# Two attention and expert tiles on one core: PSUM banks of tile 0's first attention and of tile 1's last stage

## The edit

In tile 0, the four score steps S0 of the first attention get banks 0, 1, 5 and 6 in place of 0 and 1 by turns, and the four PT0 get 2, 3, 7 and 5 in place of 2 and 3 by turns. In tile 1's last stage h1 goes round four banks (5, 6, 3, 1) in place of three, and y1 round three (7, 2, 4) in place of two. The aT transposes of tile 0 move from bank 5 to bank 0. The waits that named a bank by number take it from `banks_of` now, and ScalarE's wait before tile 1's k1 is on tile 0's S1 step `LAST_S1` (3), the same step as before. All four order strings are new; each has the same steps of the same streams as before, merged otherwise.

```diff
+LAST_S1 = 3
...
-MERGE = ("000010000000000000000000000000100000010000011000110100100111011011212120211111112121202112121222"
...
+MERGE = ("000000000010000000000000001000001000010001000000011110101100010101112122210111211112122211122222"
...
     if name == "S0":
-        return [j % 2]
+        return [j % 2] if t else [(0, 1, 5, 6)[j]]
     if name == "PT0":
-        return [2 + j % 2]
+        return [2 + j % 2] if t else [(2, 3, 7, 5)[j]]
...
     if name == "aT":
-        return [0] if t else [5]
+        return [0]
     if name == "h1":
 
-        return [(5, 6, 3)[j % 3]] if t else [5 + j % 2]
+        return [(5, 6, 3, 1)[j % 4]] if t else [5 + j % 2]
     if name == "y1":
-        return [(7, 2)[j // C1 % 2] if t else 7] if j % C1 == C1 - 1 else []
+        return [(7, 2, 4)[j // C1 % 3] if t else 7] if j % C1 == C1 - 1 else []
...
-                    wait_emptied(pe, 2 + j % 2, "PT0", j, t)
+                    wait_emptied(pe, banks_of("PT0", j, t)[0], "PT0", j, t)
...
-                    wait_full(act, 1, "S1" if t else "S0", SUBS - 1, 1 - t)
+                    if t:
+                        wait_full(act, 1, "S1", LAST_S1, 0)
+                    else:
+                        wait_full(act, banks_of("S0", SUBS - 1, 1)[0], "S0", SUBS - 1, 1)
...
+                    b = banks_of("S0", j, t)[0]
                     act.wait_ge(max_done[t], j + 1)
...
-                    ins.then_inc(free[j % 2], 1)
+                    ins.then_inc(free[b], 1)
...
-                    row_max(j % 2, "S0", j, t)
+                    row_max(banks_of("S0", j, t)[0], "S0", j, t)
```

More of the change, by code:

```diff
@@ L209 @@
[L209 to L215, removed]
@@ L218 @@
[L218 to L224, removed]
@@ L227 @@
[L227 to L233, removed]
+MERGE = ("000000000010000000000000001000001000010001000000011110101100010101112122210111211112122211122222"
+         "111122222221221222122222222121262222212222221222221222222012121122022001213301300333603033333103"
+         "323033033363010000363303333303033033303333030330033331333003333333033031033330310301441304444414"
+         "144444444441441014444444144414404400144414444444444441414144444444144414441441444114414444444441"
+         "444144444444444444444414441444444444444444414444441414441444444411444155515541541155455555555555"
+         "555555555555555555555555555555555555555555555555555555555555555455555555555555555555555455555555"
+         "5555555555555555555555555555555555555555555555555")
@@ new lines @@
+MERGE_VECTOR = ("000000000000000000000001000000010001000000110000000110111110000102111112211121121201212122111222"
+         "221021122212222122212222222221122221222221212211222221222222121202220212210313013101333030033333"
+         "303330300333033333003333033363043331333033163000030333333000303033334333300330333330114446114044"
+         "444440041444044444414414141444444444444144441444414444414444444141444414441444114144444444144444"
+         "444441444144444444440144144444444444445444444414444114441444444141414141555451454555555555555555"
+         "555555555555555555555556555555555555555555555555555555555555555545555555555555555455555551555555"
+         "5555555555555555555555555555555555555555555555555")
@@ new lines @@
+MERGE_SCALAR = ("000000000000000000100000000000001000000000100110001110011001101101101111122121212112122212212212"
+         "221112222122222022222222222121112222221222212221221122121221120210031002201102233223330300133333"
+         "333320300333303033033333303000333033030333033033330333030330033333030100614463134344410164443346"
+         "444310444041143441444444431414044444444444414444444144141444444441411441444114144441444444144444"
+         "414444444444444444444444444441444441444141444141444444444441444415151515155515554555555555555555"
+         "445455555555555555555555455555555455555555555555555555555555555555555555455545555555555555555555"
+         "5555555555555555555555555555455555555555555555555")
@@ new lines @@
+MERGE_GPSIMD = ("000200001000000000000000210010000101000000101001000010010001100111101120221022211212221111102221"
+         "122222212211221112221212222024221222223122122222202112013222222211222211023333333013332233103332"
+         "003333113303034144303303434004033333333330333344333004344004000014434434301344330343403444334034"
+         "304310001141644461441434314444434444444444414444144443641441164444144144404444414444444444414444"
+         "444141441415144444044401444444115444444051444444514451441445444441455551455555555555555445555555"
+         "555555555555455555545555555055554555155555505554554555455151555555555555555555555155555555555555"
+         "5555551555555555555555555555515555555555555555555")
@@ L895, in _ @@
                     if t and j == 0:
-                        wait_full(act, 1, "S0", SUBS - 1, 0)
+                        wait_full(act, banks_of("S0", SUBS - 1, 0)[0], "S0", SUBS - 1, 0)
                     copy_out(b, kp[:, j, :], name, j, t)
                 elif name == "k1":
-                    wait_full(act, 1, "S1" if t else "S0", SUBS - 1, 1 - t)
+                    if t:
+                        wait_full(act, 1, "S1", LAST_S1, 0)
+                    else:
+                        wait_full(act, banks_of("S0", SUBS - 1, 1)[0], "S0", SUBS - 1, 1)
                     wait_full(act, 0, name, j, t)
@@ L931, in _ @@
                         cols = slice(SEQ * h, SEQ * h + SEQ)
-                        ins = act.activation(ex0[:, j, cols], BANK[j % 2][:, cols], ACT.Exp,
+                        ins = act.activation(ex0[:, j, cols], BANK[b][:, cols], ACT.Exp,
                                              bias=mx0[t][:, j, h:h + 1], accum_out=sm0[t][:, j, h:h + 1])
-                    ins.then_inc(free[j % 2], 1)
+                    ins.then_inc(free[b], 1)
                 elif name == "exp1":
                     if j == 0:
-                        wait_full(act, 3, "PT1" if t else "PT0", SUBS - 1, 1 - t)
+                        last = "PT1" if t else "PT0"
+                        wait_full(act, banks_of(last, SUBS - 1, 1 - t)[0], last, SUBS - 1, 1 - t)
                     act.wait_ge(max_done[t], SUBS + 2 * j + 1)
@@ L1102, in _ @@
                 elif name == "exp0":
-                    row_max(j % 2, "S0", j, t)
+                    row_max(banks_of("S0", j, t)[0], "S0", j, t)
                 elif name == "exp1":
                     if j == 0:
-                        wait_full(dve, 3, "PT1" if t else "PT0", SUBS - 1, 1 - t)
+                        last = "PT1" if t else "PT0"
+                        wait_full(dve, banks_of(last, SUBS - 1, 1 - t)[0], last, SUBS - 1, 1 - t)
                     for half in range(2):
@@ L1114, in _ @@
                 elif name == "norm0":
-                    wait_emptied(dve, j % 2, "S0", j, t)
+                    wait_emptied(dve, banks_of("S0", j, t)[0], "S0", j, t)
                     dve.reciprocal(ri[t][:, j, :], sm0[t][:, j, :]).then_inc(inv_done[t], 1)
```

## The program it belongs to

```python
x = x + L0_xattn(layernorm(x), ctx)       # 8 heads of 64, sequences of 64 tokens
x = x + L0_ffn(layernorm(x))              # 16 experts, top 4: rms norm, h = t @ w1 + b1,
                                          # min(h, 7) * sigmoid(1.702 h) * 8, @ w2 + b2, weighted
x = x + L1_xattn(layernorm(x), ctx, ctx)  # 16 heads of 8
x = x + L1_ffn(layernorm(x))              # 8 experts, top 2 of a softmax: silu(x @ W1[e]) @ W2[e], weighted
# (the last line is y = L1_ffn(...), added to x)
```

## Where the time went without the edit

| | |
|---|---|
| median of 3 runs | 283.32 us (282.77 to 308.38) |
| profiled execution, its own time | 285.15 us |
| its span, slowest core | 283.6 us (cores 278.2 to 283.6) |
| PE busy | 265.4 us, 94% |
| DVE busy | 216.0 us, 76% |
| ACT busy | 201.1 us, 71% |
| POOL busy | 148.5 us, 52% |
| chain that ended last | PE 65%, DVE 11%, ACT 10%, issue 7%, DMA 3%, POOL 3% |

### Profiler output for the unedited kernel

How to read it: one execution, slowest core, us unless ns; L and a number is a source line. 1 busy time by engine, 2 the same in 40 slices (tenths; PEclk the granted TensorE clock), 3 DMA queues, 4 the chain that set the end, 5 groups by cost and what they waited for, 6 DMA issues and landing times.

```text
span 283.6 us, 6376 instructions; the slowest of 8 cores (278.2 to 283.6 us)
## 1 busy us (share of the span) xinstructions
PE 265.4 (94%) x1773; PEld 194.3 (69%) x1773; DVE 216.0 (76%) x555; ACT 201.1 (71%) x478; POOL 148.5 (52%) x123
## 2 busy tenths in 40 slices
PE   7998898999999997799999899999999899799995
PEld 3742474547788774568897686668887687576775
DVE  0526878798778998999988867987667876378785
ACT  2576959999856955877949758899867358576760
POOL 2135036695565734615346150797667338698850
PEclk9999999999999999999999889999999999999999
DMA  5999300000000000000000000020110000901001
GB/s 156 273 341 328 159 0 2 0 5 1 0 2 0 5 0 2 1 0 2 3 1 2 0 0 3 3 76 37 39 39 3 0 2 2 235 25 40 0 0 39
DMA packets 3985, 12.99 MB, mean 46 GB/s; under 512 B 464, under 2 KB 864, under 8 KB 3440
## 3 DMA queue, kind: packets, MB, share of 16 engines
q1 hardware_dynamic: 3952, 12.59, 14.4%
HBM read 12.03 MB, written 0.56 MB: 44 GB/s over the span
## 4 chain that ended last, share of the span: by engine, by line
PE 65%; DVE 11%; ACT 10%; issue 7%; DMA 3%; POOL 3%; DVEq 1%; ACTq 0%; POOLq 0%; SPq 0%
PE ps L593 8%; PE ps L594 7%; PE ps L597 7%; PE ps L747 6%; PE ps L861 4%; ACT ex L932 3%; PE ps L846 3%; PE ps L849 3%; PE ps L847 3%; PE ps L797 3%; PE ps L786 3%; PE ps L650 2%; DVE x_at L1217 2%; PE ps L777 2%; DMA kp<-r_rows 2%
## 5 line engine op out<-in xcount | busy, mean ns | idle before, releaser
L1338 POOL TENSOR_TENSOR work<-work 128x512 f32<-128x512 f32 x32 | 40.9, 1280 | 37.9 <-ACT work L972 37.9
L988 ACT ACTIVATE work<-ps 128x512 f32<-128x512 f32 x64 | 38.2, 599 | 19.3 <-PE ps L597 18.6
L1217 DVE SCALAR_TENSOR_TENSOR x_at<-ps,r,x_at 128x128 f32<-128x128 f32 x128 | 35.8, 342 | 3.9 <-PE ps L747 2.8
L747 PEld LDWEIGHTS ps<-w,work 128*128 128x128 f32 x256 | 32.1, 191 | 9.7 <-issue 8.5
L747 PE MATMUL ps<-w,work 128*128 128x128 f32 x256 | 34.8, 279 | 2.4 <-DVE work L1204 1.2
L521 POOL TENSOR_TENSOR s_lo<-work,s_hi 128x512 fp32r<-128x512 f32 x16 | 21.1, 1321 | 29.3 <-ACT s_hi L993 25.4
L969 ACT ACTIVATE work<-work 128x512 f32<-128x512 f32 x32 | 20.3, 635 | 13.8 <-DVE work L1204 13.7
L1235 DVE SCALAR_TENSOR_TENSOR work<-work,ps 128x512 f32<-128x512 f32 x32 | 21.5, 682 | 10.3 <-ACT work L988 9.6
L993 ACT ACTIVATE s_hi<-work 128x512 fp32r<-128x512 f32 x33 | 21.0, 638 | 10.3 <-DVE work L1227 8.2
L1227 DVE SCALAR_TENSOR_TENSOR work<-work,ps 128x512 f32<-128x512 f32 x32 | 21.2, 681 | 7.6 <-ACT work L988 7.5
L1303 POOL TENSOR_TENSOR rs<-vv,minus_half 128x4 f32<-128x4 f32 (+1 forms) x8 | 9.4, 1173 | 32.8 <-DVE vv L1076 29.3
(11 more groups left out here) (203 smaller groups left out, 679.4 us busy)
## 6 DMA issues: line engine op xcount, KB each, us to landing
work<-w SPq DMA_DIRECT2D x1, 2048.0 KB, 17.2
w_sb<-w SPq DMA_DIRECT2D x1, 2048.0 KB, 25.6
kp<-r_rows SPq DMA_DIRECT2D x7, 256.0 KB, 6.9
Cw<-r_rows SPq DMA_DIRECT2D x5, 256.0 KB, 3.2
work<-w10T SPq DMA_DIRECT2D x1, 1024.0 KB, 11.2
w<-w20T SPq DMA_DIRECT2D x1, 1024.0 KB, 20.7
ex<-qk SPq DMA_DIRECT2D x1, 512.0 KB, 5.1
ctx_t<-ctxT SPq DMA_DIRECT2D x2, 256.0 KB, 8.7
```

The source lines that it names most:

```text
L747: mm = pe.matmul(BANK[b][:, P * s:P * s + P], s0[:, j % 3, P * s:P * s + P], w20[:, j, :], start=True, stop=True, skip_group_check=True)
L988: act.activation(s1t[:, j % 6, :] if t else th1[:, j % 2, :], BANK[b], ACT.Tanh, scale=0.5).then_inc(th1_ready[t], 1)
L1217: ins = dve.scalar_tensor_tensor(out=x_at[t][:, s, :], in0=BANK[yb][:, P * s:P * s + P], scalar=r0[t][:, s, j:j + 1], in1=x_at[t][:, s, :] ...
L1338: pool.tensor_tensor(s0[:, j % 3, :], s0[:, j % 3, :], g0[:, j % 3, :], ALU.mult).then_inc(s0_ready[t], 1)
```

## Forecast, written ahead of the run

TensorE was taken to bound most of the kernel, with short holes where it waits for a bank or another engine. The terms 1.8 + 0.8 + 1.2 = 3.8 us off 283.3 gave 279.5 us, range 275.5 to 283.5 us.

## Timing with the edit

The kernel now needs 0.86% less time.

| | before | after |
|---|---|---|
| median | 284.43 us (13 runs) | 281.69 us (13 runs) |
| ratio after / before | | 0.9914, 95% interval 0.9887 to 0.9940 |
| profiled execution, its own time | 285.15 us | 282.83 us |
| its span, slowest core | 283.6 us | 281.3 us |

The account below looks back on a forecast made before the run.

Parts of the forecast that it names:

- The wait of 1.8 us at y1: Tile 1's last stage, third expert: with three y1 banks only the fourth expert needs the first's bank; whole 1.8 us off.
- The fourth h1 bank, 0.8 us: Tile 1's last stage: a fourth h1 bank takes 0.8 us of the 1.2 us in which h1 waited for VectorE's chunk.
- The first attention, 1.2 us: Tile 0's first attention: own banks remove S0's 0.9 us wait, help the transpose's 0.9 us; 1.2 us after loss at ScalarE.
- The middle, put at nothing: Middle of the kernel, reordered by new strings with no bank changed: nothing in the sum, range widened to both sides.
- The way to a slower time: Middle order: tile 1 work ahead of tile 0's experts delays tanh steps TensorE waits for; about 286 us.

## Afterwards

### Why the forecast had the direction and not the size

The main cause of the 0.9% is that tile 1's routing weights leave for DRAM about 5 us earlier under the new order strings, so that VectorE no longer stands up to 3.5 us for their way back. Three runs carry this. With only that wait taken away in the kernel before (other weights, already on the chip, in their place) the ratio was 0.9927. With the changed kernel complete but for the early send it was 0.9984. With it complete but for the third y1 bank it was 0.9926. The whole change has 0.9914. On core 0, whose span fell by 3.5 us, 2.4 us are what the late transfer had cost TensorE around the third expert of tile 1, 0.7 us come from h1's banks and aT's move, and 0.35 us from ahead of that stage.

More banks did not lower the price of a late transfer. From the last y1 product of tile 1's second expert to the end of its last stage the kernel before took 35.0 us on a core with an early transfer; a late one cost VectorE's wait less 1.0 us on top (1.3 us for a wait of 2.3 us, 2.5 us for 3.5 us). With all new banks and the old order strings it was 34.4 us, and the same on top (1.3 us for 2.3 us, 1.7 us for 2.7 us). So the banks gave 0.6 us there on every core, and the early send took away what came on top.

That the forecast had the direction is in part luck: its largest term was won by the order strings that came with the banks, and not by the bank that it was put down to.

- **The wait of 1.8 us at y1.** The prediction took it off because a third y1 bank puts the need for the first one several us later. The wait went, but the reason was wrong, and this is the step that failed: it looked at the bank that TensorE waited for and not at what held the engine that empties it. The third bank alone gave 0.9995 (0.9954 to 1.0037). VectorE works its instructions off in order, so behind the product that needs the transfer the evictions of h1 stood as well, and TensorE then waited up to 1.3 us for an h1 bank. The gain at this place, 1.9 us on core 0, came from the order strings, for which the prediction put nothing in the sum: with the new strings and two y1 banks the stretch was as short on all cores (5.60 us).
- **The core that the waits were read on.** It was core 4, whose transfer came late (VectorE waited 3.5 us; 0.5 us on core 5). The time is that of the slowest core, so this wait did count, yet it was one of several things that make a core the slowest. Another 1.6 us of core 4's time (233.84 for core 0's 232.25 us from the first k0 to the start of the last stretches) was a fall of the clock in the middle, and the changed kernel has such falls too. Core 4 before:

```profile
160.00:180.00 20.00, 19.70 (x121) 15.30 (x120) 14.66 (x48) 14.28 (x33) 5.55 (x4) 0.91 0.01 1
```

  In the profiled executions core 0 went from 281.5 to 278.0 us and core 5 from 278.2 to 278.0 us (with a first k0 0.8 us later than before), and the slowest core after is one with a late start (281.3 us) or with a clock of 0.994 (280.0 us). So 3.5 us on one core became 2.4 us of the time.
- **The fourth h1 bank, 0.8 us.** The waits behind this term were misread. The 1.2 us for VectorE's chunk name line 1235, which is the branch of tile 0; tile 1's is line 1227. They are still 1.2 us after the change. A gain of about the size forecast is there all the same, by luck: with h1 on four banks and aT out of bank 5 the third to the fifth expert took 11.63 us in place of 12.36 us on cores with an early transfer. The two edits were not tried apart. By the gaps in the trace of before, some 0.25 us of it were an h1 step that came late and 0.5 us an h1 step that waited for aT to be emptied from bank 5, for which the forecast had no term. In the time the two edits alone are not clear of none (0.9974, 0.9933 to 1.0015).
- **The first attention, 1.2 us.** This term was mis-sized, and it was lost again. Two cores that began alike, core 2 before and core 0 after: start of the first k0, of tile 0's residual and of tile 1's. Before:

```profile
9.15 0.47 PE L593 MATMUL ps<-op_hi,A 128*128 128x512 f32 x1
...
39.56 0.69 DVE L1136 TENSOR_TENSOR x_at<-ps,x_at 128x512 f32<-128x512 f32 x1 [0.44 <-PE ps L697]
...
93.14 0.69 DVE L1136 TENSOR_TENSOR x_at<-ps,x_at 128x512 f32<-128x512 f32 x1
```

After:

```profile
9.28 0.47 PE L594 MATMUL ps<-op_hi,A 128*128 128x512 f32 x1
...
39.35 0.69 DVE L1143 TENSOR_TENSOR x_at<-ps,x_at 128x512 f32<-128x512 f32 x1 [0.70 <-PE ps L698]
...
93.31 0.69 DVE L1143 TENSOR_TENSOR x_at<-ps,x_at 128x512 f32<-128x512 f32 x1 [0.89 <-PE ps L698]
```

  Counted from the first k0, the stage ends 0.34 us earlier (30.07 for 30.41 us), and at tile 1's residual nothing is left (84.03 for 83.99 us). The score step's wait for the exponentials, 0.9 us, did go, and the transpose's wait for a value copy grew from 0.9 to 1.5 us. The prediction expected a loss behind the stage, as ScalarE was busy for 9.72 us of 10 from 60 to 70 us, and kept 1.2 us. ScalarE is at 9.72 us there after too, and TensorE now waits 0.5 us for a copy of it in that window, on core 0:

```profile
PE ps L729 <- ACT zT L966: 0.5, 1, 0.5
```

  TensorE was busy for 10.00 us of these 10 before, so it had no hole there in which earlier work could be taken up.
- **The middle, put at nothing.** It gave 0.4 us: counted from the first k0, the residual of tile 0's second attention came at 140.78 us on core 0 after and at 141.25 us on core 2 before, and that much is still there at the start of the last stage (231.90 for 232.37 us).
- **The way to a slower time.** It was said to be the order of the middle, and did not come about. The order can cost time in another place: the new strings with the old banks took 1.0252 of the time of before, as tile 1's keys then waited 5.5 us for tile 0's exponentials.

What stays open: why the same load lands sooner on some cores (a median of 4.1 us on core 2 and of 6.9 us on core 4 before). And the banks' share: with all banks new and the routing late the ratio was 0.9942 (0.9908 to 0.9976) with the old strings and 0.9984 (0.9955 to 1.0014) with the new ones. The intervals overlap, so the times show only which cause is the larger; the split in us is that of single cores' traces.

### What to carry to other kernels

When an engine waits for a PSUM bank, follow the wait to the engine that empties it and to what that engine stands for; if this is a transfer, every eviction behind it in that engine's order stands too. Another bank for the step that waits only moved the wait here, and spare banks for the steps behind it too did not make it cheaper. Start a round trip through DRAM as soon as its data can be had, and check the place in the order of every engine that feeds it, as a step moved on one engine alone can make another stand. Look at all cores before pricing a wait that involves a transfer: it may be 0.5 us on one and 3.5 us on another, and the time is the slowest core's.

### What the runs showed of the hardware

- A small VectorE operation on two SBUF tensors stood while GpSimd ran one. A product of 128 x 32 took 0.18 us alone, and 1.26 us when it started 0.08 us after a GpSimd subtraction of 1.29 us, ending 0.05 us behind it. The Trainium skill, "SBUF — State Buffer", section "Who interferes with whom", calls the shared port pair an exclusive lock; the trace agrees, with the numbers just given.
- A hole of TensorE can be followed by a lower clock, on some cores and not on others. With the routing moved ahead in the old kernel, TensorE stood 2.6 us at one product on all eight cores. Behind it the granted clock was 0.50 from 234 to 237 us on core 0, the level of 1.2 GHz, and matmuls followed each other at about 0.43 us in place of 0.23 us. The Trainium skill, "TensorE: Matmul & The Clock Gate", Part 1, says that the gate passes half of the pulses when the engine has not been busy; that agrees with these rows. The cores 4, 5 and 7 had such a fall too, and the cores 1, 2, 3 and 6 stayed at 1.00.
- A third granted clock, 0.81, stood on two cores of one die to the end of the kernel in three of the profiled executions. In the one just told, cores 4 and 5 had it from 250 to 280 us while the six others were at 1.00; they took 287 us, the others 282 to 283 us. With the routing sent a little earlier still it was cores 4 and 5 again, and with the new strings on the old banks 6 and 7 (270 to 280 us). In all three TensorE had stood 2.6 us or longer in one piece earlier in the kernel (1.8 us at most in the kernel before); no run here shows what set it off or chose the cores.
- SyncE waits for the 16 KB store of the routing weights to land before it issues the first load back. From issue to issue that took 1.5 to 1.6 us on all cores before (237.85 to 239.38 us on core 4) and 1.6 to 3.6 us after (230.76 to 233.99 us on core 0). So of 5.2 us of earlier start 3.2 us reached the load on core 0; on core 2 the store left 4.8 us earlier and the load 4.7 us. No run here shows why the store took longer on some cores.
